# Experts computed for chosen tokens only, in 23 sorted slots, and the loop over head groups unrolled

**Profiler page.** One profiled execution on the slowest core, in us unless ns is written; L12 is line 12 of the kernel. 1 busy time (PEld: TensorE's weight loads), 2 busy tenths in 40 slices (PEclk: granted clock), 3 DMA queues, 4 the chain that ended last, 5 costly groups with the idle time before them and its releaser, 6 DMA issues.

```text
span 1699.2 us, 37352 instructions
## 1 busy us (share of the span) xinstructions
PE 1642.1 (97%) x11336; PEld 1476.3 (87%) x11336; DVE 1369.2 (81%) x2958; ACT 1192.9 (70%) x3057; POOL 471.5 (28%) x663
## 2 busy tenths in 40 slices
PE   5899999999999999999989999999998999999998
PEld 3788998998888899899977989889997898988988
DVE  7798888877679888878768888788776988788776
ACT  4677777667567677677757777767675877767775
POOL 3443322310054422311015433131103633231200
PEclk9999999999999999999999999999999999999999
DMA  4000000000100000000010000000001000000002
GB/s 129 24 12 5 4 3 4 3 3 23 38 12 13 4 5 4 3 4 2 29 33 18 6 5 4 3 4 3 2 29 34 20 5 4 5 3 5 3 1 84
DMA packets 24042, 25.31 MB, mean 15 GB/s; under 512 B 2080, under 2 KB 22560, under 8 KB 23840
## 3 DMA queue, kind: packets, MB, share of 16 engines
q1 hardware_dynamic: 23840, 22.82, 4.4%
HBM read 20.72 MB, written 2.10 MB: 13 GB/s over the span
## 4 chain that ended last, share of the span: by engine, by line
PE 88%; DVE 5%; issue 3%; ACT 3%; DMA 1%; DVEq 0%; ACTq 0%; SPq 0%
PE bank L1164 49%; PE o_bank L1164 21%; PE pt_bank L1234 13%; PE bank L1255 2%; PE bank L1204 1%; PE bank L1221 1%; DMA w_raw<-in_w_in 1%; ACT bank L758 1%; ACT bank L756 0%; DVE acc L993 0%; DVE t_same L1026 0%; DVE hid_lo L981 0%; ACT hid_hi L766 0%; DVE t_same L1022 0%; DMA acc<-in_x 0%
## 5 line engine op out<-in xcount | busy, mean ns | idle before, releaser
L1064 DVE TENSOR_TENSOR pT_lo<-pt_bank,pT_hi 128x512 fp32r<-128x512 f32 (+1 forms) x576 | 373.7, 656 | 132.3 <-ACT pT_hi L832 130.4
L832 ACT ACTIVATE pT_hi<-pt_bank 128x512 fp32r<-128x512 f32 (+1 forms) x576 | 331.4, 580 | 200.7 <-PE o_bank L1164 103.8
L813 ACT ACTIVATE probs<-bank,neg_max 128x512 f32<-128x512 f32 (+3 forms) x640 | 401.6, 634 | 73.4 <-DVE neg_max L1057 44.0
L659 POOL TENSOR_TENSOR t_swap<-qk_raw,table_swap 128x256 f32<-128x256 f32 (+1 forms) x256 | 153.1, 629 | 936.2 <-ACT t_same L782 935.9
L1052 DVE TENSOR_REDUCE neg_chunk_max<-bank 128x1 f32<-128x512 f32 (+3 forms) x576 | 344.8, 617 | 51.7 <-PE bank L1164 44.5
L1164 PE MATMUL o_bank<-pT_hi,v_hi 128*128 128x256 f32 x1088 | 329.4, 303 | 5.6 <-ACT oT L839 3.7
L1234 PE MATMUL pt_bank<-ident_f,probs 128*128 128x128 f32 x2176 | 308.1, 273 | 0.7 <-DVE pT_lo L1064 0.6
L1164 PE MATMUL o_bank<-pT_hi,v_lo 128*128 128x256 f32 x1088 | 307.1, 282 | 0.0
L1164 PE MATMUL o_bank<-pT_lo,v_hi 128*128 128x256 f32 x1088 | 306.7, 282 | 0.0
L1234 PEld LDWEIGHTS pt_bank<-ident_f,probs 128*128 128x128 f32 x2176 | 249.2, 140 | 22.1 <-DVE pT_lo L1064 3.0
L1164 PE MATMUL bank<-kT_hi,qT_hi 128*128 128x512 f32 (+3 forms) x640 | 249.3, 390 | 0.0
(11 more groups left out here) (144 smaller groups left out, 3238.0 us busy)
## 6 DMA issues: line engine op xcount, KB each, us to landing
w_raw<-in_w_in SPq DMA_DIRECT2D x9, 640.0 KB, 3.8
angles<-in_cos_sin SPq DMA_DIRECT2D x66, 64.0 KB, 1.8
w_raw<-in_w_o SPq DMA_DIRECT2D x5, 512.0 KB, 3.8
expert_raw<-in_w_fc SPq DMA_DIRECT2D x9, 256.0 KB, 2.7
expert_raw<-in_w_proj SPq DMA_DIRECT2D x9, 256.0 KB, 2.7
acc<-in_x SPq DMA_DIRECT2D x4, 512.0 KB, 5.4
out<-acc SPq DMA_DIRECT2D x4, 512.0 KB, 4.1
probs<-in_w_in SPq DMA_DIRECT2D x1, 640.0 KB, 8.3
```

Of the source, the lines that this page charges most:

```text
L659: ins = pool.tensor_tensor(t_swap[:, heads, a], qk_raw[:, heads, b], table_swap[:, i:i + 1, a].to_broadcast([P, n, 64]), ALU.mult)
L813: act.activation(probs[:, u, h % 2, c * CHUNK:c * CHUNK + w], bank("scores", t, h, c)[:, 0:w], ACT.Exp, bias=neg_max[:, u, h % 2:h % 2 + 1 ...
L832: act.activation(pT_hi[:, n % PT_RING, 0:w], pt_bank[n % 2][:, 0:w], ACT.Copy)\
L1064: dve.tensor_tensor(pT_lo[:, n % PT_RING, 0:w], pt_bank[n % 2][:, 0:w], pT_hi[:, n % PT_RING, 0:w].bitcast(F32), ALU.subtract)\
```

**Old kernel.**

| What | Value |
|---|---|
| Median time of three runs | 1703.34 us (1702.03 to 1703.7) |
| Span of the profiled execution | 1699.2 us |
| PE busy | 1642.1 us (97%), 11336 matmuls |
| PEld (weight loads, beside PE) busy | 1476.3 us (87%) |
| DVE busy | 1369.2 us (81%) |
| ACT busy | 1192.9 us (70%) |
| POOL busy | 471.5 us (28%) |
| Chain that ended last | PE 88%, DVE 5%, issue 3%, ACT 3% |
| Instructions | 37352 |

**Reference program.**

```python
xn = _layernorm(x, axis=-1)
x = x + _L0_attn_ref(xn, ...) + _L0_ffn_ref(xn, w_router, w_fc, w_proj)

# _L0_ffn_ref: N = 2048 tokens, C = D = 256, E = 8 experts, TOP_K = 2
router_logits = x_flat @ w_router
top_vals, top_idx = jax.lax.top_k(router_logits, TOP_K)
probs = jax.nn.softmax(top_vals, axis=-1)
w_tok = jnp.zeros((N, E), dtype=x.dtype).at[rows, top_idx].add(probs)
h = jnp.einsum('nc,ecd->ned', x_flat, w_fc)
h = jnp.square(jax.nn.relu(h))
y = jnp.einsum('ned,edc->nec', h, w_proj)
out = jnp.einsum('nec,ne->nc', y, w_tok)
```

**Modification.** The experts are computed for chosen tokens only. At the start the kernel ranks each token within its two experts by matmuls with 0/1 matrices, gives each expert as many slots of 256 rows as it needs (23 slots always suffice), and scatters the normalised rows into a DRAM buffer `xs` by 32 indirect DMAs from GpSimd. The buffer is filled beforehand with rows of `x` by DMA. Each slot is then loaded, transposed on TensorE, multiplied by the weights of the expert that its number selects, and stored to a second DRAM buffer `yb`. After the last slot, 32 indirect DMAs gather each token's two rows, and they are added with their shares. The gathered rows lie in the memory of the transposed input, so a gather waits for the last Q, KV and gate product. The loop over groups becomes straight code: one plan orders all 64 tiles, the 23 slots and the prologue together. The attention arithmetic stays.

```diff
+SLOT = 256
+NSLOT = S * 2 // SLOT + E - 1
+DUE = {"start": 45.0, "per_step": 1.16, "per_chunk": 0.63, "per_tile": 3.1, "scale": 1.0, "qkv": -53.13,
+       "rope": -13.87, "turn": -30.86, "v_lo": -16.14, "gate": 5.0, "inv": 2.8, "turn_gate": 9.45, "og": 6.48,
+       "out": 20.46, "out_add": 12.11, "scores": -12.35, "max": -7.91, "exp": -3.43, "prob_step": 1.94,
+       "pv": 7.88, "p_hi": 2.22, "p_lo": 1.0, "moe": 110.0, "moe_step": 43.84, "moe_evict": -3.9,
+       "route": 29.9, "scatter": 80.39, "next_w": -19.58, "window": 0.02}
...
+            add("pool sc", ("scatter", t, j), 1.1, [("route_c",), ("fill", FILLS - 1)], DUE["scatter"] + 3 * t + 1.5 * j, 2.5)
...
+            add("act QKV", ("kv_take", g, t), 0.48, [("KV", g, t), ("pv", g - 1, T - 1, 1, t // 2) if g else None,
+                                                     ("scatter", T - 1, 1) if n_t == T // 2 else None],
+                b0 + DUE["rope"])
...
+    for m in range(NSLOT):
+        at = DUE["moe"] + DUE["moe_step"] * m
+        ev = at + DUE["moe_evict"]
+        add("sp moe", ("xs_load", m), 0.45, [("scatter", T - 1, 1)] if m == 0 else [("y_store", m - 1)],
+            at - 12, 2.5)
+        add("sp moe", ("fc_load", m), 1.2, [("pj_lo", m - 1) if m else ("route_c",)], at - 12, 3.0)
+        add("sp moe", ("pj_load", m), 0.45, [("fc_lo", m)], at - 10, 3.0)
+        add("act fc", ("fc_hi", m), 0.52, [("fc_load", m), ("H", m - 1) if m else None], at - 5)
+        add("dve fc", ("fc_lo", m), 0.6, [("fc_hi", m)], at - 5)
+        add("act fc", ("pj_hi", m), 0.52, [("pj_load", m), ("Y", m - 1) if m else None], at - 1)
+        add("dve fc", ("pj_lo", m), 0.6, [("pj_hi", m)], at - 1)
+        add("pe MOE", ("XS", m), 0.44, [("xs_load", m), ("Y", m - 1) if m else None], at)
+        add("act MOE", ("xs_hi", m), 0.48, [("XS", m)], ev)
+        add("dve MOE", ("xs_lo", m), 0.6, [("xs_hi", m)], ev)
+        add("pe MOE", ("H", m), 1.44, [("xs_lo", m), ("fc_lo", m)], at)
+        add("act MOE", ("square", m), 1.15, [("H", m)], ev)
+        add("act MOE", ("hid_hi", m), 0.48, [("square", m)], ev)
+        add("dve MOE", ("hid_lo", m), 0.6, [("hid_hi", m)], ev)
+        add("pe MOE", ("Y", m), 1.44, [("hid_lo", m), ("pj_lo", m)], at)
+        add("act MOE", ("y_take", m), 0.48, [("Y", m)], ev)
+        add("sp moe", ("y_store", m), 0.45, [("y_take", m)], at + 8, 2.5)
...
+            add("pool ga", ("gather", t, j), 1.1, [("y_store", NSLOT - 1)] + used, 1500 + t, 2.5)
+        add("dve comb", ("comb", t), 0.8, [("gather", t, 0), ("gather", t, 1)], 1500 + t)
...
-            with pe.Fori(0, KV) as g:
-                for step in order["pe"]:
-                    kind, a = step[0], step[1:]
-                    if kind in FILLS:
-                        wait_bank_free(pe, g, *step)
-                    if kind == "H":
-                        m, d = a
-                        cols, ds = slice((m % 4) * CHUNK, (m % 4 + 1) * CHUNK), slice(d * P, (d + 1) * P)
...
-                        three(bank("H", m, d)[:], [(fc_hi[:, c, ds], fc_lo[:, c, ds]) for c in range(CT)],
-                              [(xT_hi[:, c, cols], xT_lo[:, c, cols]) for c in range(CT)])\
-                            .then_inc(filled.sem, 1)
...
+            for step in order["pe"]:
+                kind, a = step[0], step[1:]
+                if kind in FREED_BY:
+                    wait_bank_free(w, step)
...
+                elif kind == "H":
+                    m = a[0]
+                    w.wait_ge(fc_lo_done, m + 1)
+                    w.wait_ge(xs_lo_done, m + 1)
+                    for d in range(2):
+                        ds = slice(d * P, (d + 1) * P)
+                        ins = three(bank("H", m)[:, d * SLOT:(d + 1) * SLOT],
+                                    [(fc_hi[:, c, ds], fc_lo[:, c, ds]) for c in range(CT)],
+                                    [(feat_hi[:, c, :], feat_lo[:, c, :]) for c in range(CT)])
+                    ins.then_inc(filled, 1)
+                elif kind == "Y":
+                    m = a[0]
+                    w.wait_ge(pj_lo_done, m + 1)
+                    w.wait_ge(hid_lo_done, m + 1)
+                    for k in range(2):
+                        tokens = slice(k * P, (k + 1) * P)
+                        ins = three(bank("Y", m)[:, k * C:(k + 1) * C],
+                                    [(feat_hi[:, d, tokens], feat_lo[:, d, tokens]) for d in range(2)],
+                                    [(pj_hi[:, d, :], pj_lo[:, d, :]) for d in range(2)])
+                    ins.then_inc(filled, 1)
...
+                elif kind == "scatter":
+                    t, j = a
+                    w.wait_ge(routing, routing_place)
+                    w.wait_ge(xs_filled, 16 * FILLS)
+                    pool.indirect_dma_start(xs, bass.IndirectOffsetOnAxis(place[:, j, t:t + 1], 0), xn[t], None)\
+                        .then_inc(scattered, 16)
+                elif kind == "gather":
+                    t, j = a
+                    w.wait_ge(y_stored, 16 * NSLOT)
+
+                    w.wait_ge(filled, max(fill[product, G - 1, T - 1] for product in ("Q", "KV", "G")))
+                    pool.indirect_dma_start(gathered_rows[:, j, t, :], None, yb,
+                                            bass.IndirectOffsetOnAxis(place[:, j, t:t + 1], 0))\
...
+                elif kind == "comb":
+                    t = a[0]
+                    w.wait_ge(gathered[t // 4], 16 * 8)
+                    w.wait_ge(acc_done, acc_before[step])
+                    for j, share in enumerate((p0, p1)):
+                        dve.scalar_tensor_tensor(acc[:, t, :], gathered_rows[:, j, t, :], share[:, t:t + 1], acc[:, t, :],
+                                                 ALU.mult, ALU.add).then_inc(acc_done, 1)
```

More of the change, by code:

```diff
@@ L248, in plan_group, with banks_for @@
     held = [None] * NBANK
-    width = [1]
+    width = ["any"]
+    place = dict.fromkeys(queues, 0)
+    ready = {}
+    def banks_for(step):
+        if step[0] == "scores":
+            return SCORE_BANKS[len(chunks_of(step[2]))]
+        return OTHER_BANKS[width[0]]
     def bank_for(step):
-        if step[0] == "scores":
-            allowed = SCORE_BANKS[len(chunks_of(step[1]))]
-        else:
-            allowed = OTHER_BANKS[width[0]]
         free = []
-        for b in allowed:
+        for b in banks_for(step):
             if held[b] is None:
                 free.append((0.0, b))
-            elif freed_by_step(held[b]) in done:
-                reader = freed_by_step(held[b])
-                free.append((done[reader] + HANDOVER[on[reader]][0], b))
+            else:
+                reader = (FREED_BY[held[b][0]], *held[b][1:])
+                if reader in done:
+                    free.append((done[reader] + HANDOVER[on[reader]][0], b))
         return min(free) if free else None
     left = sum(len(q) for q in queues.values())
+    active = {q: q.split()[0] for q in queues}
     while left:
         best = None
-        for queue, waiting in queues.items():
-            if not waiting:
-                continue
-            step, engine = waiting[0], queue.split()[0]
-            if any(x not in done for x in needs[step]):
-                continue
-            start = max([0.0] + [done[x] + (HANDOVER[on[x]][engine != "pe"] if on[x] != engine else 0.0)
-                                 for x in needs[step]])
-            if step[0] in FILLS:
+        for queue, engine in active.items():
+            step = queues[queue][place[queue]]
+            start = ready.get(step)
+            if start is None:
+                start = 0.0
+                for x in needs[step]:
+                    at = done.get(x)
+                    if at is None:
+                        break
+                    if on[x] != engine:
+                        at += HANDOVER[on[x]][engine != "pe"]
+                    if at > start:
+                        start = at
+                else:
+                    ready[step] = start
+                if step not in ready:
+                    continue
+            if step[0] in FREED_BY:
                 free = bank_for(step)
@@ L280, in plan_group @@
                     continue
-                start = max(start, free[0])
-            start = max(start, clock[engine])
-            now = start <= clock[engine] + DUE["window"]
-            key = (start if not now else clock[engine], due[step])
+                if free[0] > start:
+                    start = free[0]
+            now = clock[engine]
+            key = (now if start <= now + DUE["window"] else start, due[step])
             if best is None or key < best[0]:
-                best = (key, queue, step, engine, start)
+                best = (key, queue, step, engine, max(start, now))
+        if best is None:
+            raise ValueError("the plan stands still before " + repr([queues[q][place[q]] for q in active]))
         _, queue, step, engine, start = best
-        queues[queue].pop(0)
```

(175 more changed lines are left out.)

1595 lines of the change are left out of this document (750 added, 845 removed).

**Predicted.** The prediction took TensorE, busy 97% of the span, as the bound: 1703 - 105 (experts) - 12 (start) - 10 (loop boundaries) + 10 (thinner filler) + 5 (tail) = about 1591 us, between 1558 and 1630 us.

**Outcome.** The edit saved 3.1% of the run time.

The changed kernel takes 1650.68 us (median of 4, 1649.58 to 1653.14), before 1703.02 us: a ratio of 0.9689 (95% interval 0.9675 to 0.9703), so 52 us faster. 112 us had been forecast.

A forecast was written before the change was run, and what follows sets the result against it.

The forecast's parts named there:

- busy 97% of the span: Whole kernel: TensorE, busy 97% of the span and 88% of the chain, was taken as the bound.
- the 105 us of matmuls that the experts lose: Experts' H and Y products and slot transposes on TensorE: 181 us before, 76 us after, about 105 us less.
- The start: Start of the kernel: routing no longer stands ahead of attention, where TensorE idled 20 of 43 us; perhaps 12 us less.
- The end: Tail: gathers wait for the last gate product, and 32 indirect DMAs with 32 additions must fit; 5 us more.
- The boundaries of the loop: Three loop boundaries between groups, one showing TensorE 3.28 us busy in 5, go away; perhaps 10 us less together.
- thinner filler: Where early tiles run, VectorE is nearly full and keeps the splitting, so TensorE waits there; 10 us more.
- The way to a slower kernel: Slots run one after another; at 70 us each, not 44, the kernel takes about 1750 us; slower had chance 0.04.

**Why the prediction was wrong.**

**The main cause: TensorE's time did not set the kernel's time one for one.** The prediction took "busy 97% of the span" for a bound, and counted the 105 us of matmuls that the experts lose as 105 us of time. That is the step that failed. The saving itself came, and was larger: from each matmul's start to the next one's, the experts' work fell from 190.7 to 77.2 us, 113 us. But the other matmuls, the same in number in attention, took 30.0 us more, a term that the prediction put at nothing, and TensorE stood idle 32.1 us more, where its sum had 7 us less (12 and 10 less, 10 and 5 more). Against the forecast that is 8 us better, 30 worse and 39 worse, 61 in all. Attention hands every piece of its work from TensorE to ScalarE and VectorE and back (scores, maximum, exponential, transposes, high part, low part, product with V), and the experts' matmuls had filled time in these hand-offs. With fewer of them, TensorE waits for the same hand-offs with less to do.

Cutting the changed kernel's slot products to a third showed it by itself: 41 us of matmuls went, the mean clock of the profiled executions stayed at 0.991, and the kernel became 9 us shorter (1650.68 to 1641.83 us; two runs, 4 and 14 us shorter). TensorE's idle time rose by 21 us, nearly all between 100 and 1585 us, and its other matmuls took 7 us more. The same cut in the old kernel took away 112 us of matmuls, as much as the change does, and gave 30 us (1704.27 to 1674.59). A part was lost to the clock, whose mean fell from 0.991 to 0.972: by an estimate from the time at the lower level, at most 32 us, so that 50 us are missing without it. The other way round, with every old matmul kept and the experts' steps on ScalarE and VectorE made light in seven of eight jobs, the old kernel became 20 us shorter (1701.35 to 1681.04; by an estimate at most 7 of them by a clock of 0.996 in place of 0.992), though VectorE was busy only 81% and ScalarE 70%. And with 140 of the experts' 191 us of matmuls gone from the old kernel, and most of their work on the other engines, it still took 1651.27 us.

Where these 62 us stand (30 of longer matmuls, 32 of idle time) shows that the hand-offs in a thinner middle are not all of it. Some 27 us are in the first 100 us, 19 in the middle, 16 at the end. At the start and the end the filler is not only thinner but absent: 150 of the old kernel's expert matmuls started in the first 100 us, and in the changed one the first starts at 167 us and the last at 1361 us. There the copies at the start and the gathers at the end add waits of their own, told below.

Where the trace had warned: a TensorE matmul counts as busy for some 280 to 430 ns, while the next one mostly starts after 110 to 230 ns (medians: 120 ns at 256 columns, 232 ns at 512), so a wait of less than the rest lies inside "busy". The mean of the first product with V rose from 303 to 314 ns with the same 1088 matmuls. The Trainium skill, page Perfetto Trace Analysis, section Identifying the Most-Contended Engine, says that "matmul busy % (`TensorMatrix` occupancy) is not a good measure of how close you are to roofline", and names instead the share of the peak arithmetic and the weight loads' busy share. The trace agrees: the weight loads' share was 87% where the matmuls had 97%. The same section would take the engine with the highest occupancy first. Here that is TensorE by either number (weight loads 84% after, VectorE 80%), and 41 us off it still returned only 9.

**The start, forecast 12 us shorter, became longer.** That is the second step that failed. TensorE was idle 44 of the first 100 us, before 25. Twelve copies that fill the slot buffer (6 MB) were issued among the first loads. The load of w_o, 512 KB, issued behind them, landed 17 us after its issue (median of all four of them: 4.0 us); ScalarE stood 10.7 us before it in its fixed order, and the transposes of x stood behind. GpSimd stood before the layer norm tables, which landed at 20.3 us, and the normalisation of x stood behind them. With the copies behind every early load, and the tables behind the first reciprocal roots, the kernel took 1634.81 us, 16 us less. Attention's first projection then started at 24.1 us, against 32.2 with the change alone and 33.2 before: routing had left the path, and the waits for these loads had hidden it. Yet TensorE was still idle 33 of the first 100 us, more than before, with no experts to fill them. Moved back by less, the copies only hit the next load of weights (12.6 and 16.0 us to landing), and 0 to 3 us came of it. The Trainium skill, page DMA: Bandwidth & Descriptors, section Two DMAs through the same engine are not ordered, states that descriptors of one queue on one DMA engine start in order. That fits the loads of w_o and of weights, issued from the copies' own queue behind them. It does not explain the tables: their last load was issued at 10.8 us, ahead of the copies (from 12.3 us), and took 9.4 us, against 6.7 us with the copies moved away.

**The end, forecast 5 us longer, cost 11 to 13.** Leaving out gathers and additions gave 1637.34 us, 13 us less by the medians and 11 by the ratios. A gather starts every 1.25 us (0.95 us on GpSimd and 0.30 us beside it), 32 of them take 40 us, and the additions stand in VectorE's fixed order ahead of attention's last splits. One addition waited 7.2 us for its gather, and TensorE 7.0 us for the split behind it.

**The boundaries of the loop (10 us less) and thinner filler (10 us more)** cancelled in TensorE's idle time in the middle, 27 us before and 30 after, as forecast. Around the three old boundaries (420 to 520, 820 to 940 and 1220 to 1340 us) it fell from 23 to 12 us; in the rest of the middle it rose from 4 to 18. But the filler's larger part there was not idle time; it was the stretch of other matmuls, 16 to 17 us in the middle, which the sum had left out.

**The way to a slower kernel, slots at 70 us each, did not come.** The loads of the slots run from 159.7 to 1292.0 us, 51 us each, and the last slot's store is issued at 1362.2 us, 230 us ahead of the first gather.

What stays open is how the 52 us divide between cheaper experts and the new order, and which hand-off costs how much. With most of the experts' work cut, the old program took 1651.27 us and the new one 1615.58; but 51 us of their matmuls were left in the one and 14 in the other, and up to 26 us may be the clock, so the 36 us do not measure the order. All cuts kept an order planned for the full experts; one planned anew for less work was not tried.

**What to carry to other kernels.**

An engine that is busy 97% is a bound only if its instructions follow one another at their own rate; compare start-to-start times and the weight loads' share, and take away a part of its work in a trial before a sum counts it whole. In a program with a fixed order on each engine, work that fills waits costs less than its own time, and its removal gives less: here 0.2 to 0.3 us for each us of matmuls (9 for 41, 30 for 112). Where such filler goes, look first at the stretches that wait on their own: here the start, the end and the changes of group. A large transfer without a hurry belongs behind every early load that an engine waits for in order, and the last gathers belong where the work behind them does not need their engine.

**What was not expected of the hardware.**

With the 6 MB of copies from DRAM to DRAM ahead of them, loads of 512 and 640 KB landed 12.6 to 17 us after issue, where the same loads took 3.9 to 4.0 us in the median. And the old kernel, made thinner on TensorE, had a lower clock as well: with two thirds of the old experts' matmuls gone, the mean granted clock fell from 0.991 to 0.972. In the first 100 us TensorE was busy 67 us in place of 75, and the mean there was 0.83 in place of 0.95, so more of that stretch ran at the lower of the two levels, 1.2 GHz. The changed kernel with two thirds of its slot products gone kept its 0.991.
